# Expert stage fed by a gather through inverted slots, with the weight held in PSUM

## The chip, the cores and the metric

The kernel runs on one core of one Trainium2 chip. The metric is the device time of one execution in microseconds (us). Before the change the median of three runs is 1223.76 us (1223.28 to 1223.92).

## The reference

One transformer layer in fp32 on x of 2 sequences x 1024 tokens x 512 features.

```
x = x + attention(layernorm(x))       # 16 heads, 4 key/value groups, head size 128, rope, alibi,
                                      # tanh cap 30, causal, output projection + bo
xn = layernorm(x)
probs = softmax(xn @ router_w.T)      # 32 experts; top1_w, top1_idx = max, argmax
w = clip(round(weight / 0.5), -1, 1) * scale[:, None]
y = xn @ (w * expert_masks[e]).T      # e = the token's own expert
x = x + y * top1_w
```

Each token (row) goes through one expert only. There are 2048 tokens and 32 experts. An expert has its own mask of 512 x 512, applied to one shared ternary weight.

## The kernel before, in words

The program is written by hand for the engines TensorE (PE), VectorE (DVE), ScalarE (ACT), GpSimd (POOL) and SyncE (SP), each with its own instruction order; semaphores join them. The first part runs 32 heads (16 for each of two batches, `for h in range(HEADS)`). `steps(h)` lists each head's pieces: scores, `pv`, the rotation of the next q, the sum of probabilities (`sum`), and the output projection of the head before (`out`). `EXTRA` hangs the second normalization and the routing of batch 0 on heads 18 to 31. `steps(HEADS)` is what remains of head 31 after the loop, and `TAIL` holds the routing of batch 1: transposes (`r2`), router products (`lg`), transposed logits (`lt`), ranks (`rk`). Parts 0, 1 and 2 of the routing are 8 tiles of batch 0, and twice 4 tiles of batch 1; a tile is 128 tokens.

Routing gives each token an expert (`pick`, a one-hot over 32) and its rank among the tokens of that expert (`rank` on TensorE, `slots` on VectorE). Its slot is expert x 128 + rank. The row of a token is its normalized values (512), gate, expert, two token numbers, and x itself (512), 1028 floats in all.

Rows reach the experts through HBM. In heads 1 to 12, SP copies `empty_rows` over the table `rows_d` (4096 slots and 2048 more for overflow), 512 slots at a time. Batch 0's rows are put together in `early_rows` by two SP copies (L439, L440) once its slots are known. GpSimd sends every tile of rows to its slots by an indirect DMA (`send_row`, L1435), 8 tiles for batch 0 and 8 for batch 1 out of `late_rows`. Then SP reads 128 consecutive slots for each expert into one of six `row_in` buffers (L464).

The expert stage has 32 rounds. TensorE turns the rows of expert e+1 (4 transposes, L505 into `ctx_ps`), ScalarE copies them to `row_t` and converts the token numbers to `out_idx`, TensorE multiplies expert e (4 fp32 products of 128x512, two instructions each, L697) into one of four banks of `score_ps`. VectorE weights the mask of expert e+3 (L1210, mask by `weight_t`, 128x2048, both in SBUF) and then adds product times gate to x (L1255). GpSimd stores 128 rows by an indirect DMA (L1463) whose range check drops the empty slots. SP loads masks of 1 MB into 18 places, in groups as memory comes free, and later ones as experts finish; masks and row blocks share SP's queue.

`weight_t` is made ternary by three VectorE passes behind head 31 (L1201, L1203, L1205) and multiplied by the scale in the middle of the late routing (L1239). GpSimd splits the last `wo_in` (L1305) for head 31's output projection. If an expert has more than 128 tokens, an overflow loop behind the experts runs; it does not run here.

Of the kernel before, what the change touches and what calls it, by code (L numbers as in the profile page):

```python
# [9 lines left out]
ALU = mybir.AluOpType  # L10
ACT = mybir.ActivationFunctionType
AX = mybir.AxisListType
# [21 lines left out]
ACC, X1 = D + 4, D + 4  # L34
ROW = X1 + D
GATE, EXPERT, TOKEN = D, D + 1, D + 2

SLOTS = E * P
NO_TOKEN = 2 * B * T
CLEARED = 512  # L40
# [55 lines left out]
def steps(h):  # L96
# [17 lines left out]
    else:  # L114
# [6 lines left out]
PRELUDE = ([(-1, "q", 0), (-1, "k", 0), (-1, "q", 1), (-1, "k", 1)] + [(-1, "v", j) for j in range(NT // 2)])  # L121
TAIL = ([(HEADS, "r2", t) for t in range(NT, NT + 4)] + [(HEADS, "lg", 2), (HEADS, "r2", NT + 4), (HEADS, "lt", 2)]
        + [(HEADS, "r2", t) for t in range(NT + 5, TILES)]
        + [(HEADS, "rk", 1), (HEADS, "lg", 3), (HEADS, "lt", 3), (HEADS, "rk", 2)])
# [3 lines left out]
JOBS = PRELUDE + [(h, *s) for h in range(HEADS + 1) for s in steps(h) if s[0] in BANKED] + TAIL  # L128
# [47 lines left out]
ROW_BUFS, Y_BANKS, Y_BUFS = 6, 4, 4  # L176

def block_kernel(nc, x, w, wo, bo, cosines, sines, negslopes, reach_near, reach_far, ident_in, token_in, past_in,
                 expert_ids_in, earlier_in, empty_rows, router, weight, scale, masks, rows_d, x1_token_d, out):  # L180
    ctx = ExitStack()
    with ctx:
# [16 lines left out]
        def sem(name):  # L199
# [3 lines left out]
        acc = sb("acc", [P, TILES, ACC])  # L203
# [3 lines left out]
        tokens = sb("tokens", [P, TILES, 2])  # L207
        past = sb("past", [P, TILES])
# [12 lines left out]
        one_hot = sb("one_hot", [P, NT, E], BF16)  # L221
# [8 lines left out]
        slot_parts = sb("slot_parts", [P, 4, NT])  # L230
        slot_i = sb("slot_i", [P, TILES], U32)
# [51 lines left out]

        early_at = e0 + 3 * 8192
        early_rows = at(early_at, "early_rows", [P, NT, ROW])
# [7 lines left out]
        row_in = [sb(f"row_in{i}", [P, ROW]) for i in range(ROW_BUFS)]  # L293
        row_t = sb("row_t", [P, 2, D])
        y = [sb(f"y{i}", [P, D]) for i in range(Y_BUFS)]
        out_idx = [sb(f"out_idx{i}", [P, 1], U32) for i in range(Y_BUFS)]
# [4 lines left out]
        second = base + NT * ACC * 4  # L301
        free = [[e0 + 8192 * i for i in range(3)], [base, base + 8192], [after, after + 8192, second, second + 8192],
                [early_at + 8192 * i for i in range(4)], [e1 + 8192], [e2 + 8192 * i for i in range(4)]]
# [9 lines left out]
        y_ps = [score_ps[:, i // 2, i % 2 * 512:(i % 2 + 1) * 512] for i in range(Y_BANKS)]  # L313
# [5 lines left out]
        ones_set, tokens_in, numbered = sem("ones_set"), sem("tokens_in"), sem("numbered")  # L319
# [4 lines left out]
        wo_landed, wo_split_hi, wo_split_lo = sem("wo_landed"), sem("wo_split_hi"), sem("wo_split_lo")  # L324
        ln_step, ln_root, ln_normed = sem("ln_step"), sem("ln_root"), sem("ln_normed")
# [10 lines left out]
        rows_cleared, x1_stored = sem("rows_cleared"), sem("x1_stored")  # L336
        routing_in, l2_normed = sem("routing_in"), sem("l2_normed")
        route, route_exp = sem("route"), sem("route_exp")
        acc_copied, early_in = sem("acc_copied"), sem("early_in")
        rows_sent = [sem(f"rows_sent{i}") for i in range(B)]  # L340
# [3 lines left out]
        weighted, idx_set = sem("weighted"), sem("idx_set")  # L344
# [11 lines left out]
        x1_token_rows = x1_token_d.rearrange("(t p) n -> p t n", p=P)  # L356
        over = SLOTS // P

        PICK, SLOT = 8, (10, 8, 9)
# [3 lines left out]
        COUNTED = ROUTED[3] + 3  # L365
# [4 lines left out]
        def _(sp):  # L370
# [17 lines left out]
            for t in range(4):  # L388
                sp.dma_start(acc[:, t, 0:D], x_rows[0, :, t]).then_inc(x_in[t], 16)
            sp.dma_start(w_in[:, :], w_source(0)).then_inc(w_landed, 16)  # L390
            sp.dma_start(w_first[:, :], w_source(1)).then_inc(w_landed, 16)
            for half in range(2):
# [3 lines left out]
                if half == 0:  # L396
                    for t in range(4, NT):
                        sp.dma_start(acc[:, t, 0:D], x_rows[0, :, t]).then_inc(x_in[t], 16)
# [68 lines left out]
            for e in range(ROW_BUFS):  # L467
                load_rows(e)
# [1078 lines left out]
```

## Time and profile before

| | us |
|---|---|
| median of the runs | 1223.76 |
| profiled execution, its own time | 1224.74 |
| its span | 1222.8 |
| PE busy | 1118.8 (91%) |
| DVE busy | 940.3 (77%) |
| ACT busy | 651.6 (53%) |
| POOL busy | 848.2 (69%) |

Busy times and start times come from one execution, taken by the hardware profiler. Starts are counted from the start of the span. HBM read 106.77 MB and written 44.17 MB are counted over the span; the packets of all queues moved 124.64 MB. The end of a matmul is modelled, and the granted clock is a share of TensorE's full 2.4 GHz.

### The profile page before, as it was taken

The page shows a single profiled execution, that of the slowest core. Times are in us where ns is not written, and L with a number is a line of the kernel's source. Part 1 is how long each engine was busy: PE and PEld are TensorE (multiplying, and loading weights), DVE is VectorE, ACT ScalarE, POOL GpSimd, SP SyncE. Part 2 cuts the span into 40 slices and gives each one's busy share as a digit, 9 for nine tenths or more (in the row PEclk, how much of TensorE's full clock was granted, in tenths as well). Part 3 has the DMA queues.
Part 4 walks back from the last instruction along what each step waited for, and adds up shares of the span by engine and source line. Part 5 has one row for each costly group of instructions (what it writes and reads, how often), then busy time and mean ns, then how long its engine had stood idle before and what let it go on. Part 6 is the DMA issues. An engine that isn't in the chain of part 4 may idle for free. (4 is left out here: it accounts for less than half of the span.)

```text
span 1222.8 us, 15881 instructions
## 1 busy us (share of the span) xinstructions
PE 1118.8 (91%) x5519; PEld 890.7 (73%) x5519; DVE 940.3 (77%) x1262; ACT 651.6 (53%) x865; POOL 848.2 (69%) x822
## 2 busy tenths in 40 slices
PE   4979999999999998899999999999999987459996
PEld 3868888888888886788888888888787765124443
DVE  7668888885888996758888888589886689457773
ACT  3366666664665676555666666466576553212110
POOL 3398887785878885678888778687786546315553
PEclk9989999999999998999999999999999989769998
DMA  5022224314133200010200001100100029989951
GB/s 190 18 86 87 96 87 143 109 26 155 51 127 110 84 21 18 18 29 16 100 27 18 26 18 27 36 9 18 35 18 10 9 78 372 394 345 418 404 198 46
DMA packets 34255, 124.64 MB, mean 102 GB/s; under 512 B 5239, under 2 KB 5623, under 8 KB 29184
## 3 DMA queue, kind: packets, MB, share of 16 engines
q1 hardware_dynamic: 29168, 110.93, 25.6%
q0 software_dynamic: 4864, 12.63, 2.8%
q8 instruction: 45, 0.74, 0.3%
q14 instruction: 34, 0.28, 0.1%
q10 hardware_dynamic: 144, 0.07, 0.0%
HBM read 106.77 MB, written 44.17 MB: 123 GB/s over the span
## 5 line engine op out<-in xcount | busy, mean ns | idle before, releaser
L1344 POOL TENSOR_TENSOR psums<-psums,probs 128x512 f32<-128x512 f32 (+3 forms) x256 | 264.9, 1035 | 77.1 <-ACT probs L751 62.7
L748 ACT ACTIVATE probs<-probs 128x1024 f32<-128x1024 f32 (+1 forms) x160 | 155.9, 974 | 182.9 <-DVE probs L983 182.2
L989 DVE TENSOR_TENSOR p_lo<-probs,p_hi 128x1024 fp32r<-128x1024 f32 (+1 forms) x160 | 191.9, 1199 | 25.2 <-ACT p_hi L761 24.6
L1030 DVE SCALAR_TENSOR_TENSOR acc<-work,rinv,acc 128x512 f32<-128x512 f32 x248 | 179.7, 745 | 32.8 <-PE work L496 32.1
L761 ACT ACTIVATE p_hi<-probs 128x1024 fp32r<-128x1024 f32 (+1 forms) x160 | 155.0, 969 | 70.7 <-POOL probs L1334 52.0
L751 ACT ACTIVATE probs<-probs 128x1024 f32<-128x1024 f32 (+1 forms) x160 | 156.2, 976 | 5.2
L494 PE MATMUL work<-xt_hi,w_hi 128*128 128x512 f32 x320 | 130.2, 407 | 8.4 <-DVE xt_lo L1011 5.5
L494 PE MATMUL ctx_ps<-p_hi,v_hi 128*128 128x512 f32 (+3 forms) x384 | 131.5, 342 | 6.6 <-DVE p_lo L989 6.3
L494 PE MATMUL work<-wo_hi,ctx_hi 128*128 128x512 f32 x256 | 112.7, 440 | 23.3 <-DVE acc L1030 8.5
L494 PE MATMUL score_ps<-q_hi,k_hi 128*128 128x512 f32 (+3 forms) x384 | 133.6, 348 | 0.3 <-POOL k_lo L1322 0.3
L495 PE MATMUL ctx_ps<-p_lo,v_hi 128*128 128x512 f32 (+3 forms) x384 | 133.7, 348 | 0.0
L496 PE MATMUL score_ps<-q_hi,k_lo 128*128 128x512 f32 (+3 forms) x384 | 133.6, 348 | 0.0
L495 PE MATMUL score_ps<-q_lo,k_hi 128*128 128x512 f32 (+3 forms) x384 | 133.6, 348 | 0.0
L496 PE MATMUL ctx_ps<-p_hi,v_lo 128*128 128x512 f32 (+3 forms) x384 | 133.4, 347 | 0.0
L495 PE MATMUL work<-xt_lo,w_hi 128*128 128x512 f32 x320 | 126.6, 396 | 0.0
L496 PE MATMUL work<-xt_hi,w_lo 128*128 128x512 f32 x320 | 126.4, 395 | 0.0
L1463 POOL DMA_INDIRECT out_dram<-y,out_idx x32 | 65.5, 2048 | 83.8 <-ACT out_idx L894 47.6
L983 DVE SCALAR_TENSOR_TENSOR probs<-far,slopes,score_ps 128x512 f32<-128x512 f32 x128 | 89.9, 744 | 38.7 <-PE score_ps L496 36.8
L983 DVE SCALAR_TENSOR_TENSOR probs<-near,slopes,score_ps 128x1024 f32<-128x1024 f32 (+1 forms) x96 | 105.2, 1096 | 14.8 <-PE score_ps L496 12.7
L697 PE MATMUL score_ps<-mask,row_t 128*128 128x512 f32 x256 | 116.3, 598 | 0.0
L1330 POOL TENSOR_SCALAR_AFFINE_SELECT probs<-probs 128x256 f32<-128x256 f32 x96 | 41.9, 437 | 94.4 <-ACT probs L751 94.4
L1311 POOL TENSOR_TENSOR rope_a<-rope_a,rope_b 128x512 f32<-128x512 f32 x76 | 102.9, 1354 | 2.4 <-DVE rope_b L961 2.2
(151 smaller groups left out, 2444.0 us busy)
## 6 DMA issues: line engine op xcount, KB each, us to landing
mask<-masks_dram SPq DMA_DIRECT2D x32, 1024.0 KB, 15.4
rows_scratch<-empty_rows_dram SPq DMA_DIRECT2D x12, 2056.0 KB, 8.5
row_in<-rows_scratch SPq DMA_DIRECT2D x32, 514.0 KB, 8.3
w_in<-w_dram SPq DMA_DIRECT2D x45, 256.0 KB, 2.7
wo_in<-wo_dram SPq DMA_DIRECT2D x32, 256.0 KB, 2.7
early_rows<-acc SPq DMA_DIRECT2D x1, 2064.0 KB, 9.7
acc<-x_dram SPq DMA_DIRECT2D x8, 256.0 KB, 5.3
acc<-x_dram SPq DMA_DIRECT2D x1, 2048.0 KB, 8.4
```

Of the source, the lines that this page charges most:

```text
L494: mm(dst, lh, rh, start=first, stop=False, skip_group_check=skip)
L495: mm(dst, lh, rl, start=False, stop=False, skip_group_check=skip)
L496: return mm(dst, ll, rh, start=False, stop=last, skip_group_check=skip)
L697: last = mm(y_ps[e % Y_BANKS], row_t[:, e % 2, c * P:(c + 1) * P], mask[e % n_masks][:, c * D:(c + 1) * D], start=c == 0, stop=c == DC - 1)
L748: f(probs[:, s, 0:w_], probs[:, s, 0:w_], ACT.Tanh, scale=1.0 / (TANH_CAP * DH ** 0.5)).then_inc(tanhed, 1)
L751: f(probs[:, s, 0:w_], probs[:, s, 0:w_], ACT.Exp, scale=TANH_CAP).then_inc(exped, 1)
L761: f(p_hi[:, c % S_SLOTS, 0:w_], probs[:, c % P_SLOTS, 0:w_], ACT.Copy).then_inc(p_split_hi, 1)
L983: last = v.scalar_tensor_tensor(out=dst, in0=reach, scalar=slope, in1=src, op0=ALU.mult, op1=ALU.add)
L989: v.tensor_tensor(p_lo[:, s, 0:w_], probs[:, c % P_SLOTS, 0:w_], p_hi[:, s, 0:w_].bitcast(F32), ALU.subtract).then_inc(p_split_lo, 1)
L1030: v.scalar_tensor_tensor(out=to, in0=work[:, i % 2, :], scalar=rinv[:, t:t + 1], in1=tile, op0=ALU.mult, op1=ALU.add).then_inc(bank_read, 1)
L1311: p.tensor_tensor(rope_a[:, j % 2, :], rope_a[:, j % 2, :], rope_b[:, j % 2, :], ALU.add).then_inc(rope_sum, 1)
L1344: p.tensor_tensor(sums, sums, a, ALU.add).then_inc(p_added, 1)
```

## The change

The row table has 2048 rows in token order, normalized values and x side by side (1024 floats), and is written by plain DMAs. x of batch 0 goes there in head 17 as before, its normalized values in head 29, and batch 1's rows in two stores issued by ScalarE. No slot is cleared. Slots are inverted on chip: for each tile, a comparison of the ranks with 0 to 127 (`match_slot`) and the one-hot times token number and times gate (`match_value`) are multiplied on TensorE, and the sum over 16 tiles gives for each expert and slot the token (`slot_token`) and the gate (`slot_gate`). Empty slots get a number beyond the table. GpSimd gathers the rows of an expert by `slot_token`, with a range check that skips empty slots, and stores with the same index. The finished weight is written to PSUM (`weight_ps`, in place of `score_ps`), and products go to the two banks of `work`. The last split of wo moves from GpSimd to VectorE. The weight passes move behind the late norms. The masks have 18 places in groups of 7, 2, 4 and 5 (before 3, 2, 4, 4, 1 and 4).

```diff
-ACC, X1 = D + 4, D + 4
-ROW = X1 + D
+ROW = 2 * D
-ROW_BUFS, Y_BANKS, Y_BUFS = 6, 4, 4
+ROW_BUFS, Y_BANKS, Y_BUFS = 6, 2, 4
...
+           + [... (HEADS, "lg", 3), (HEADS, "lt", 3), (HEADS, "mt", 0), (HEADS, "mt", 1), (HEADS, "rk", 2),
+           (HEADS, "mt", 2)])
+        weight_ps = score_ps[:, :, :].rearrange("p a n -> p (a n)")
+        match_ps, total_ps = ctx_ps[:, 1, 0:2 * E], ctx_ps[:, 0, 0:E]
@@ sync
-                    sp.dma_start(rows_d[some], empty_rows).then_inc(rows_cleared, 16)
+                if h == L2_HEAD + 1:
+                    sp.wait_ge(l2_normed, NT)
+                    sp.dma_start(table[:, 0:NT, 0:D], acc[:, 0:NT, :]).then_inc(early_stored, 16)
-            sp.dma_start(early_rows[:, :, 0:ACC], acc[:, 0:NT, :]).then_inc(acc_copied, 16)
-            sp.dma_start(early_rows[:, :, X1:ROW], x1_token_rows).then_inc(early_in, 16)
             load_masks(len(free[0]))
+            sp.wait_ge(early_stored, 16)
             load_masks(len(free[1]))
+            sp.wait_ge(bank_filled, JOB[(HEADS, "out", 0)] + 1)
+            sp.dma_start(scale_t[:, :], scale).then_inc(scale_in, 16)
             sp.wait_ge(bank_read, EMPTIED[JOB[(HEADS, "out", NT - 1)]])
             load_masks(len(free[2]))
-            sp.wait_ge(rows_sent[0], 16 * NT)
+            sp.wait_ge(bank_filled, JOB[LOGITS_JOB[3]] + 1)
+            sp.wait_ge(late_stored, 32)
+            sp.wait_ge(row_landed[1], 16)
             load_masks(len(free[3]))
-                sp.dma_start(row_in[i][:, :], rows_d[e * P:(e + 1) * P]).then_inc(row_landed[i], 16)
+            load_masks(E - n_masks)
@@ tensor
+                pe.wait_ge(wo_split_last, 1)                 # project_out of the last head
+            def match(part):
+                first, n = ((0, NT), (NT, 4), (NT + 4, 4))[part]
+                if part < 2:
+                    pe.wait_ge(matched_pool, 2 * part + 2)
+                pe.wait_ge(matched_dve, 4 if part == 2 else 1)
+                for t in range(first, first + n):
+                    last = mm(match_ps, match_slot[:, t, :], match_value[:, t, :, :].rearrange("p a e -> p (a e)"),
+                              start=t == 0, stop=t == TILES - 1, skip_group_check=True)
...
+                    pe.wait_ge(route, COUNTED)               # turn_rows, e of 0 and 1
-                    last = mm(y_ps[e % Y_BANKS], row_t[:, e % 2, c * P:(c + 1) * P],
+                    last = mm(work[:, e % Y_BANKS, :], row_t[:, e % 2, c * P:(c + 1) * P],
@@ scalar
+            act.wait_ge(l2_normed, NT + 4)
+            nc.scalar.dma_start(table[:, NT:NT + 4, :], late_rows[:, 0:4, :]).then_inc(late_stored, 16)
...
+            act.wait_ge(l2_normed, NT + 6)
+            act.wait_ge(l2_normed_dve, 2)
+            nc.scalar.dma_start(table[:, NT + 4:TILES, :], late_rows[:, 4:NT, :]).then_inc(late_stored, 16)
             keep_logits(2)
-                f(out_idx[j][:, :], row_in[i][:, TOKEN:TOKEN + 1], ACT.Copy).then_inc(idx_set, 1)
@@ vector, slots
-                step(v.tensor_copy(rows[:, :, EXPERT], m))
+                if part == 2:
+                    for j, what in enumerate((tokens, gate)):
+                        v.tensor_tensor(match_value[:, own, j, :], one_hot[:, own, :], over_experts(what[:, own], n),
+                                        ALU.mult).then_inc(matched_dve, 1)
-                step(v.tensor_tensor(own, own, number, ALU.add))
-                step(v.tensor_tensor(away, past_, own, ALU.subtract))
-                step(v.scalar_tensor_tensor(out=away, in0=number, scalar=float(P), in1=away, op0=ALU.is_ge,
-                                            op1=ALU.mult))
-                step(v.tensor_tensor(slot_i[:, batch * NT + t0:batch * NT + t0 + n], own, away, ALU.add))
+                if part:
+                    own, n = (slice(0, NT + 4), NT + 4) if part == 1 else (own, n)
+                    v.tensor_tensor(match_slot[:, own, :],
+                                    number[:, own].rearrange("p (t a) -> p t a", a=1).to_broadcast([P, n, P]),
+                                    slot_ids[:, :].rearrange("p (a s) -> p a s", a=1).to_broadcast([P, n, P]),
+                                    ALU.is_equal).then_inc(matched_dve, 1)
@@ vector, behind head 31
-            (wait for weight_in and the three passes on weight_t)
+            dve.wait_ge(wo_split_hi, HEADS)
+            v.tensor_tensor(wo_lo[:, :], wo_in[:, :], wo_hi[:, :].bitcast(F32), ALU.subtract).then_inc(wo_split_last, 1)
...
-                v.tensor_tensor(mask[e % n_masks][:, :], mask[e % n_masks][:, :], weight_t[:, :], ALU.mult
+                v.tensor_tensor(mask[e % n_masks][:, :], mask[e % n_masks][:, :], weight_ps, ALU.mult
@@ vector, behind the norms of tiles 5 and 7
+            v.tensor_scalar(weight_t[:, :], weight_t[:, :], 2.0, 1.0, ALU.mult, ALU.min).then_inc(weight_step, 1)
+            v.tensor_scalar(weight_t[:, :], weight_t[:, :], -1.0, ROUND, ALU.max, ALU.add).then_inc(weight_step, 1)
+            v.scalar_tensor_tensor(out=weight_ps..., in0=weight_t..., scalar=ROUND, in1=scale_t...,
+                                   op0=ALU.subtract, op1=ALU.mult).then_inc(weight_step, 1)
             keep_logits((HEADS, "lt", 2), 0)
             pick(1, (HEADS, "lt", 2), 0, 4, 1)
             slots(1, JOB[(HEADS, "rk", 1)], 0, 4, 1)
-            v.tensor_tensor(w3, w3, scale_t..., ALU.mult)
             keep_logits((HEADS, "lt", 3), 4)
             pick(2, (HEADS, "lt", 3), 4, 4, 1)
             slots(2, JOB[(HEADS, "rk", 2)], 4, 4, 1)
+            dve.wait_ge(slots_matched, 1)
+            v.scalar_tensor_tensor(out=slot_token[:, :], in0=match_ps[:, 0:E], scalar=float(NO_TOKEN),
+                                   in1=spare[:, :].to_broadcast([P, E]), op0=ALU.add, op1=ALU.min).then_inc(placed, 1)
+            v.tensor_copy(slot_gate[:, :], match_ps[:, E:2 * E]).then_inc(placed, 1)
@@ gpsimd
-            split_wo(HEADS - 1)
-            (send_row of 16 tiles)
+            match(0)
             root(3, STEPS_3[0] - 4, slice(0, 4))
             root(3, STEPS_3[1] - 4, slice(4, NT))
+            match(1)
+            def gather(e):
+                if e >= ROW_BUFS:
+                    pool.wait_ge(y_added, e - ROW_BUFS + 1)
+                i = e % ROW_BUFS
+                p.indirect_dma_start(row_in[i][:, :], None, rows_d,
+                                     bass.IndirectOffsetOnAxis(ap=slot_token[:, e:e + 1], axis=0),
+                                     bounds_check=B * T - 1, oob_is_err=False).then_inc(row_landed[i], 16)
+            pool.wait_ge(x1_stored, 16)
+            pool.wait_ge(early_stored, 16)
+            pool.wait_ge(late_stored, 32)
+            pool.wait_ge(placed, 1)
+            for e in range(ROW_BUFS):
+                gather(e)
             for e in range(E):
-                pool.wait_ge(idx_set, e + 1)
                 pool.wait_ge(y_added, e + 1)
-                p.indirect_dma_start(out_rows, bass.IndirectOffsetOnAxis(ap=out_idx[j][:, :], axis=0), y[j][:, :],
+                p.indirect_dma_start(out_rows, bass.IndirectOffsetOnAxis(ap=slot_token[:, e:e + 1], axis=0), y[j][:, :],
                                      None, bounds_check=B * T - 1, oob_is_err=False).then_inc(y_out[j], 16)
+                if e + ROW_BUFS < E:
+                    gather(e + ROW_BUFS)
```

## Rows read from the trace of the kernel before

**Rows 1.** Table of windows: stretch, busy us of each engine (instructions), clock, DMA share, GB/s.

```profile
1020.00:1060.00 40.00, 29.20 (x128) 16.06 (x128) 30.28 (x76) 11.28 (x19) 20.72 (x18) 0.85 1.02 393
1060.00:1084.00 24.00, 0.00 (x0) 0.00 (x0) 4.62 (x10) 0.00 (x0) 4.07 (x5) 0.50 0.85 340
1086.40:1213.30 126.90, 125.40 (x377) 60.33 (x376) 88.02 (x62) 23.14 (x62) 64.55 (x31) 0.99 0.77 300
```

**Rows 2.** Chain of waits from 1065 us on: start us, us, what.

```profile
1065.47 15.08 DMA rows_scratch<-late_rows,slot_i
...
1080.93 4.49 DMA row_in<-rows_scratch
1085.46 1.11 PE ctx_ps L505 x4
1086.57 4.74 PE score_ps L697 x8
1091.32 0.44 PE ctx_ps L505 x4
1091.75 3.44 PE score_ps L697 x8
...
1213.20 0.76 DVE y L1255
```

**Rows 3.** Timeline of VectorE: start us, us, engine line, operation, [idle before, releaser].

```profile
1000.48 0.73 DVE L1081 COPY acc<-lowest 128x8 f32<-128x8 f32 x1
...
1022.26 1.36 DVE L1203 TENSOR_SCALAR weight_t<-weight_t 128x2048 f32<-128x2048 f32 x1
...
1047.98 0.29 DVE L1049 COPY expo<-work 128x128 f32<-128x128 f32 x1 [5.09 <-PE work L599]
...
1053.28 2.29 DVE L1239 TENSOR_TENSOR weight_t<-weight_t,scale_t 128x2048 f32<-128x2048 f32 x1
...
1059.50 0.29 DVE L1085 TENSOR_TENSOR picked<-work,one_hot 128x128 f32<-128x128 f32 x1
...
1060.73 0.16 DVE L1093 TENSOR_TENSOR slot_i<-slot_parts 128x4 uint32<-128x4 f32 x1
```

**Rows 4.** Timeline of TensorE in the late routing.

```profile
1055.23 0.43 PE L599 MATMUL work<-ident,late_logits_t 32*128 32x32 f32 x4 [0.68 <-ACT late_logits_t L797]
1058.13 0.23 PE L615 MATMUL work<-one_hot,earlier_bf 128*128 128x128 bf16 x1 [2.47 <-DVE one_hot L1065]
```

**Rows 5.** Timeline of GpSimd, and the group of L1463 (ns min/median/max).

```profile
1017.90 4.64 POOL L1344 TENSOR_TENSOR psums<-psums,probs 128x512 f32<-128x512 f32 x3
1022.50 2.24 POOL L1305 TENSOR_TENSOR wo_lo<-wo_in,wo_hi 128x512 fp32r<-128x512 f32 x1
...
1028.48 0.95 POOL L1435 DMA_INDIRECT rows_scratch<-early_rows,slot_i  x1 [0.30 <-issue]
...
1054.06 2.43 POOL L1435 DMA_INDIRECT rows_scratch<-late_rows,slot_i  x1 [13.06 <-DVE slot_i L1093]
...
L1463 POOL DMA_INDIRECT out_dram<-y,out_idx x32: 982/2200/2204, 1093.0 to 1214.8; - x32
```

**Rows 6.** Groups of VectorE by form: ns min/median/max, first and last start us, forms.

```profile
L983 DVE SCALAR_TENSOR_TENSOR probs<-near,slopes,score_ps x96: 733/1268/1282, 50.6 to 1013.6; 128x1024 f32<-128x1024 f32 x64, 128x512 f32<-128x512 f32 x32
L989 DVE TENSOR_TENSOR p_lo<-probs,p_hi x160: 680/1218/2303, 57.4 to 1019.0; 128x1024 fp32r<-128x1024 f32 x128, 128x512 fp32r<-128x512 f32 x32
L1210 DVE TENSOR_TENSOR mask<-mask,weight_t x32: 2279/2281/2292, 1080.6 to 1198.8; 128x2048 f32<-128x2048 f32 x32
```

**Rows 7.** Waits (total, times, longest us), SP's issues, and landing of row_in after 1140.

```profile
ACT w_hi L731 <- DMA w_in<-w_dram: 1.1, 3, 0.4
SPq L381 <- POOL wo_lo L1305: 494.6, 31, 33.3
...
1005.33 9.08 SPq L386 DMA_DIRECT2D mask<-masks_dram  x5
1037.86 17.04 SPq L386 DMA_DIRECT2D mask<-masks_dram  x9
...
DMA to landing us min/median/max: 3.4/8.2/16.6
```

More of the change, by code:

```diff
@@ L229, in block_kernel @@
         lowest = sb("lowest", [P, TILES])
-        slot_parts = sb("slot_parts", [P, 4, NT])
-        slot_i = sb("slot_i", [P, TILES], U32)
+        number = sb("number", [P, TILES])
+        gate = sb("gate", [P, TILES])
+        slot_ids = sb("slot_ids", [P, P])
+        slot_token = sb("slot_token", [P, E], U32)
+        slot_gate = sb("slot_gate", [P, E])
         counts = sb("counts", [P, E])
@@ L616, in rank @@
                           skip_group_check=True)
-                for t in range(first):
-                    last = add(one_hot[:, t:t + 1, :], 0, n)
+                for t in range(first % NT):
+                    last = add(one_hot[:, first - 1 - t:first - t, :], 0, n)
                 for t in range(n - 1):
@@ L716, in _ @@
                         for c in range(DC):
-                            last = mm(y_ps[0], row_t[:, 0, c * P:(c + 1) * P], mask[0][:, c * D:(c + 1) * D],
+                            last = mm(work[:, 0, :], row_t[:, 0, c * P:(c + 1) * P], mask[0][:, c * D:(c + 1) * D],
                                       start=c == 0, stop=c == DC - 1)
@@ L1070, in slots @@
             def slots(part, i, t0, n, batch):
-                tiles = slice(t0, t0 + n)
+                tiles, own = slice(t0, t0 + n), slice(batch * NT + t0, batch * NT + t0 + n)
                 found, rest = picked[:, tiles, :], logits_x[:, tiles, :]
-                m = lowest[:, batch * NT + t0:batch * NT + t0 + n]
-                past_ = past[:, batch * NT + t0:batch * NT + t0 + n]
-                rows = acc[:, tiles, :] if batch == 0 else late_rows[:, tiles, :]
-                number, own, away = (slot_parts[:, j, tiles] for j in (0, 3, 2))
@@ L1082, in slots @@
                 dve.wait_ge(bank_filled, i + 1)
[L1083 to L1086 removed]
+                v.tensor_tensor(found, work[:, i % 2, 0:n * E].rearrange("p (t e) -> p t e", t=n), one_hot[:, own, :],
+                                ALU.mult).then_inc(bank_read, 1)
@@ L1438, in _, with match @@
-            pool.wait_ge(rows_cleared, 16 * ((SLOTS + B * T) // CLEARED))
-            pool.wait_ge(route, ROUTED[1])
-            pool.wait_ge(acc_copied, 16)
-            pool.wait_ge(early_in, 16)
-            for t in range(6):
-                send_row(t)
+            def match(part):
+                first, n = ((0, NT), (NT, 4))[part]
+                own = slice(first, first + n)
+                pool.wait_ge(route, ROUTED[part + 1])
+                for j, what in enumerate((tokens, gate)):
+                    p.tensor_tensor(match_value[:, own, j, :], one_hot[:, own, :],
+                                    what[:, own].rearrange("p (t a) -> p t a", a=1).to_broadcast([P, n, E]), ALU.mult
+                                    ).then_inc(matched_pool, 1)
```

246 lines of the change are left out of this document (98 added, 148 removed).

## The prediction, made before the changed kernel was run

> **What bounds the kernel now.** I read the table of windows first. From 1060 to 1084 us TensorE does nothing at all, its clock stands at 0.50, and the DMA engines are nearly full [rows 1]. From 1086.4 to 1213.3 it is busy 125.4 of 126.9 us at clock 0.99: the expert stage is bound by TensorE [rows 1]. The chain of waits says what the hole is made of: the last scatter of rows takes 15.08 us from its issue to landing, a first row block is read back in 4.49 us, two sets of four transposes follow, and the first product starts at 1086.57 [rows 2]. An expert costs TensorE 0.44 us of transposes and 3.44 us of products, 3.87 us in all; only the first, at the low clock, has 4.74 us of products [rows 2]. So a microsecond is worth its full price where it brings the first product nearer, and nothing where it eases another engine beside the products. The hole is the place to look, then whether the new feed of the expert stage keeps a pace of 3.87 us.
>
> **What goes and costs nothing to lose.** Twelve clears of the row table ran in heads 1 to 12. Over the whole kernel only 1.1 us of waiting is put down to the loads of w_in beside which they ran [rows 7], and TensorE was not what waited. I give their absence 0. The 32 index conversions on ScalarE go too; that engine waits for TensorE in this stage: 0. SP gets a wait in head 29, for the last norm of head 28, and a 2 MB store behind it; the next loads of wo and w queue behind both, but SP waits 494.6 us over the kernel for GpSimd's splits of wo alone [rows 7], so it runs far ahead: 0.
>
> **Head 31 and its end.** In the first ranking (part 0) VectorE loses the copy at L1081 (0.73 us) and the four slot steps of L1089 to L1093, 0.20 us from one start to the next [rows 3]. They stand ahead of work that a head waits for, in a head where the chain passes through several engines: at least 0, at most 1.6 us; I take -1.0, since the chain goes through this very place.
> At the end of the head GpSimd splits the last wo_in in 2.24 us, ending at 1024.74, and only then can the last output projection run [rows 5]. That split moves to VectorE, where L989's shortest, with as many columns, is 0.68 us [rows 6], and which no longer does its three weight passes here. GpSimd's three additions ahead of it took 4.64 us beside those passes [rows 5], that is 1.5 each, and the sum of probabilities on TensorE waits for them. With both gone the first projection starts with the sums instead of behind the split: 0 to -0.9, taken -0.5. What is late next is those sums.
>
> **The late normalization and picks.** The weight passes now stand behind the two VectorE norms. There the engine waits 5.09 us for the turned logits, until 1047.98 [rows 3]. Two passes like L1203 (1.36 us) and one that writes PSUM make 1.36 + 1.36 + 2.33 = 5.1 us. The third is priced from L1210, 2.28 us, plus the 0.05 us by which L983 with a PSUM operand exceeds L989 without one at 1024 columns [rows 6]. The hole covers them but for 0.1 us; behind them queue the logits' copy, the picks and, on TensorE, ranking part 1. If they run as slowly as two passes of 2.0 us it costs 1.3. Taken +0.1.
> ScalarE now waits for the norms and issues two stores ahead of its logits copy, behind which the turned logits queue. It stands waiting for TensorE there, and SP issued nine masks in 17.04 us with their waits [rows 7], so an issue is at most 1.9 us: 0, and uncovered at most that each. The stores are 4.2 MB beside four masks of 4.2 MB, which SP starts at 1037.86 [rows 7]. At the 393 GB/s of [rows 1] these 8.4 MB take 21 us, to 1059, ahead of the first gather below. The nine masks before them start where SP's first five did, at 1005.33 [rows 7]; with the weight they are 10.5 MB, 27 us, through by 1032, since the 4.2 MB of copies to early_rows and the 4.2 MB of early scatters are gone.
> In slots part 1 the pass L1239 (2.29 us) and the small slot steps go; the comparison over 12 tiles (128x1536) comes. At L1210's 2.28 us for 2048 columns [rows 6] it is about 1.75 us. VectorE is then ready near 1054, while the turned logits 3 come at 1055.66 [rows 4]: 0, and if the comparison had no cover +1.75 less 2.3, still below nothing.
>
> **From the last pick to the first gather.** One_hot of part 2 is ready just ahead of TensorE's ranking at 1058.13 [rows 4]. Six small passes follow on VectorE (sum, reciprocal, two multiplies for the values, multiply and sum on the ranks), five like L1085's 0.29 with gaps of 0.03 and one of 0.2: 1.8 us. A 128x512 comparison takes 0.68, as L989's shortest [rows 3, 6]: 1060.6. Four products of 64 columns follow. The nearest rows are four transposes, 0.43 us for the small ones of L599 and 1.11 at the low clock [rows 2, 4]; I take 0.9 with the hand-over, 1061.5. One small pass makes slot_token, 1061.8. Before, slot_i was ready at 1060.89 [rows 3], so this is +0.9. The twelve earlier products (parts 0 and 1) start at 1055.66, when TensorE has 2.5 us free until the ranking at 1058.13 [rows 4]. At 0.28 us each they take 3.3 us; the ranks are wanted only at 1059.3, so +0.2. Bounds for this whole stretch: +0.5 to +2.5. GpSimd starts an issue 0.8 us behind its index: slot_i of part 1 stood just ahead of L1239 at 1053.28, the issue is at 1054.06 [rows 3, 5]. Without the earlier gains that is 1062.8; with -1.0 - 0.5 + 0.1 it is 1061.4.
>
> **The first product.** No gather is in the trace. The fastest reading of a row block on SP's queue landed in 3.4 us [rows 7]; under load it was up to 16.6. No mask is in flight here, since SP holds its next masks until row block 1 has landed. I take 3.8 us, with GpSimd's own 0.98 in it: the first transposes at 1065.2. The second gather is 0.98 + 0.30 us behind; its transposes start at 1066.5 and take 1.11, so the first product is at 1067.6. The masks it needs are weighted in VectorE's time from 1062.5: two of 2.33 us, ready at 1067.2. The term: 1067.6 - 1086.6 = -19.0. Its bounds are -14 (landing of 8 us) and -20.
> The Trainium skill, DMA: Bandwidth & Descriptors, section Anatomy of one DMA, gives a DMA issued by GpSimd about 2.0 us plus its bytes at 436 GB/s. By that a full 512 KB block would take 3.2 us, and the sum would be an estimated 0.6 us lower; no run here shows such a gather yet.
>
> **The expert stage.** With 32 experts and no stall it is 4.74 + 31 x 3.875 = 124.9 us. Before, it was from 1086.57 to the last addition at 1213.20 [rows 2], 126.6. The difference is TensorE's waits near 1160, when row blocks queued with the masks. Bytes left for this stage are 19 masks (20 MB), 8.4 MB of gathered and 4.2 MB of stored rows, 33 MB in 125 us or 260 GB/s, under the 393 shown [rows 1]: -1.7 (0 to -1.7).
> What must keep pace. VectorE: 2.33 + 0.76 = 3.1 us of 3.87 [rows 2]. With two product banks instead of four, product e needs the addition of e-2, which has a whole expert's 3.87 us: 0. GpSimd has now two DMA instructions for each expert. The row of L1463 has 0.982 as its shortest and 2.200 as its median: 2.20 beside VectorE's mask passes, 0.98 once these are over [rows 5]. Earlier, an L1435 beside additions that read PSUM took 0.95 [rows 5], and one beside L1239, with both inputs in SBUF, took 2.43 [rows 3, 5]. With the weight in PSUM I take 0.98, so 2 x (0.98 + 0.30) = 2.6 us of 3.87. If the delay stayed it would be 5.0 us.
> The end, from the last product's end to the end of the span, holds the same addition and the same kind of scatter: 0.
>
> **The sum.** -19.0 - 1.7 = -20.7 us. The profiled execution took 1224.74 us with a span of 1222.80; it becomes 1204.0 with a span of 1202.1. The median of the runs is 1 us lower than the profiled one (1223.76), so 1203.3.
>
> **The rivals.**
> 1. GpSimd stays slow beside the mask passes. For it speaks that every L1463 in the stage but the last four has 2.2 us; against it, the 0.95 beside PSUM readers [rows 5]. Pairs of 5.0 us: gather 31 is issued 26 pairs after the first addition (1072.4), at 1202.4; landing 3.8, turning, products and end (0.4 + 0.6 + 3.4 + 9.6) bring the span to about 1220, the time to 1221. Chance 0.08.
> The Trainium skill, SBUF — State Buffer, section Who interferes with whom, says that a VectorE instruction with at most one SBUF input outside the two-port modes does not contend with GpSimd. By that rule this case is out; the trace so far agrees (0.95 against 2.43 us).
> 2. The rows come late to the start: the stores land behind the masks, or a gather takes 8 us as the scatters in the loaded stage did. Price 4 to 9 us, time 1208 to 1212. For it: the median landing of 8.2 us [rows 7]; against: the masks held back. Chance 0.13.
> 3. Slower: the range check makes the gather itself dear. Half of the 4096 slots are empty, and GpSimd has to test each. From 5.1 us for a pair of gather and scatter on, row 31 comes so late that nothing is won; a gather of 4.0 us beside a slowed scatter (4.3 + 2.5 = 6.8 us a pair) would give 1072.4 + 26 x 6.8 + 17.8 = 1267 us of span, some 1268. Against it: L1463 has the same check over the same number of indices and takes 0.98. Chance 0.04.
> 4. The hole is shorter but the gain is lost in part before it: the value and comparison products at the low clock, the weight passes at 2 us, no gain in head 31. Each is in the bounds above, together +3 to +4: 1207. Chance 0.10.
>
> **How the numbers follow.** The forecast itself has 0.65. The likeliest time is 1203.3. Its own bounds reach from 1200 (the head gains whole, the quick landing) to 1207. The range goes on through rivals 2 and 4 and toward the first: 1199.5 to 1216. About 0.2 per cent (2.4 us) is what a measurement here can tell from no change; only rival 1 with a slower start reaches it. Faster 0.94, same 0.02, slower 0.04.
>
> **What would show it.** In the windows, the stretch without any TensorE work between ranking and experts falls from 25 us to about 6; in the chain, gathers stand where the scatter and the reading stood. L1463's successors and the gathers show about 0.98 us each, the weighting of a mask 2.33; the experts' starts are 3.87 us apart from first to last. The span's total traffic falls by about 40 MB. It is wrong if GpSimd is seen busy without gaps beside the products, if the first gather waits for a store, or if the first product starts after 1073.

## The result and the profile after

The changed kernel takes 1220.99 us (median of 20 runs, 1216.29 to 1224.02); the kernel before takes 1223.76 us (20 runs, 1218.9 to 1228.48). The ratio is 0.9979 with a 95% interval of 0.9969 to 0.9989: faster by about 0.2%, where 1.7% was forecast. The profiled execution has a span of 1220.7 us.

The chain of waits of the changed kernel around the experts' start and in their ninth round (start us, us, what):

```profile
1062.41 0.66 issue
...
1064.88 5.83 DMA row_in<-rows_scratch,slot_token
1070.75 1.11 PE ctx_ps L490 x4
1071.87 5.81 PE work L698 x8
...
1092.24 14.79 DMA row_in<-rows_scratch,slot_token
1107.07 0.66 PE ctx_ps L490 x4
```

The scatter of 15.08 us and the reading back [rows 2] are gone, and the first product starts at 1071.87 instead of 1086.57. But the chain now passes through a gather again in the middle of the stage, and there it takes 14.79 us.

Windows of the changed kernel, in the columns of [rows 1]:

```profile
1065.28:1068.58 3.30, 0.70 (x4) 0.72 (x4) 3.30 (x3) 0.00 (x0) 2.58 (x3) 0.50 0.52 133
1080.00:1100.00 20.00, 20.00 (x63) 9.86 (x62) 15.36 (x11) 2.98 (x5) 10.58 (x12) 1.00 1.02 407
1100.00:1140.00 40.00, 29.34 (x87) 13.06 (x86) 20.64 (x15) 4.18 (x7) 15.29 (x15) 1.00 0.87 314
1140.00:1210.00 70.00, 69.48 (x213) 33.88 (x211) 46.90 (x34) 10.15 (x17) 31.48 (x31) 1.00 0.35 111
```

Between 1100 and 1140 us TensorE works 29.34 of 40 us. The granted clock is 1.00 (2.4 GHz), so this is waiting and no throttle. The DMA share is 0.87, not 1.02 as just before: the gathers are late while some of the 16 engines have nothing to do. In the first line, from 2.0 to 5.3 us behind the issue of the first gather, only gathers are under way, and they occupy 0.52 of the engines.

The kernel before had no such waits between the same times, at a higher rate, and only 1.3 us of them in its whole stage:

```profile
1100.00:1140.00 40.00, 40.00 (x124) 19.68 (x123) 30.76 (x21) 8.34 (x22) 22.56 (x11) 1.00 1.02 418
```

The transposes of a round's rows on TensorE show the pace:

```profile
1089.13 0.60 PE L490 MATMUL ctx_ps<-ident,row_in 128*128 128x128 f32 x4
1093.00 0.60 PE L490 MATMUL ctx_ps<-ident,row_in 128*128 128x128 f32 x4
...
1107.07 0.66 PE L490 MATMUL ctx_ps<-ident,row_in 128*128 128x128 f32 x4 [1.54 <-DMA row_in<-rows_scratch,slot_token]
1112.99 0.66 PE L490 MATMUL ctx_ps<-ident,row_in 128*128 128x128 f32 x4 [1.83 <-DMA row_in<-rows_scratch,slot_token]
1119.06 0.66 PE L490 MATMUL ctx_ps<-ident,row_in 128*128 128x128 f32 x4 [1.98 <-DMA row_in<-rows_scratch,slot_token]
```

It is 3.87 us from one expert to the next until 1097, then 4.6 to 6.2 us, then 3.87 again from 1140 on.

GpSimd and VectorE did what was expected of them. The gathers (L1457) and stores (L1470) are shown by group: count, ns least, median and most, us from first to last. The line between them is the landing of the gathers.

```profile
L1457 POOL DMA_INDIRECT row_in<-rows_scratch,slot_token x32: 990/1017/1250, 1063.3 to 1189.6; - x32
DMA to landing us min/median/max: 4.0/6.1/22.8
L1470 POOL DMA_INDIRECT out_dram<-y,slot_token x32: 982/1021/1029, 1079.3 to 1211.1; - x32
```

The moved VectorE passes in the timeline of the same kernel:

```profile
1042.91 1.22 DVE L1228 TENSOR_SCALAR weight_t<-weight_t 128x2048 f32<-128x2048 f32 x1
1044.16 1.23 DVE L1230 TENSOR_SCALAR weight_t<-weight_t 128x2048 f32<-128x2048 f32 x1
1045.42 2.30 DVE L1233 SCALAR_TENSOR_TENSOR score_ps<-weight_t,scale_t 128x2048 f32<-128x2048 f32 x1
1048.48 0.29 DVE L1049 COPY expo<-work 128x128 f32<-128x128 f32 x1 [0.76 <-PE work L586]
...
1052.79 1.76 DVE L1090 TENSOR_TENSOR match_slot<-number,slot_ids 128x1536 f32<-128x1536 f32 x1
```

A store has 1.02 us where it had 2.20 [rows 5], and VectorE still waits 0.76 us for the logits behind its weight passes, of the 5.09 it waited before [rows 3].

Where the 2.1 us between the two profiled spans come from, by four points: turned logits 3 on TensorE, first product, start of the last addition, end (the timeline puts the first product 0.2 us before the chain):

| stretch | before | after | difference |
|---|---|---|---|
| start to turned logits 3 | 1055.2 | 1055.7 | +0.5 |
| to the first product | 31.1 | 15.9 | -15.2 |
| to the last addition ("the stage") | 126.8 | 137.9 | +11.1 |
| to the end of the span | 9.6 | 11.2 | +1.6 |

### The profile page after: what moved, and what is told of

Its sections match the earlier page's. It is cut to its first block and busy times, and to the rows that moved or that the text cites. A ratio compares the mean times of both kernels' runs of the same rounds, so it can differ in the third digit from the quotient of the medians.

```text
span 1220.7 us, 15855 instructions
## 1 busy us (share of the span) xinstructions
PE 1125.6 (92%) x5551; PEld 896.1 (73%) x5551; DVE 939.0 (77%) x1250; ACT 646.8 (53%) x833; POOL 831.2 (68%) x839
## 2 busy tenths in 40 slices
DMA packets 31150, 84.63 MB, mean 69 GB/s; under 512 B 6871, under 2 KB 7383, under 8 KB 26848
## 5 line engine op out<-in xcount | busy, mean ns | idle before, releaser
L989 DVE TENSOR_TENSOR p_lo<-probs,p_hi 128x1024 fp32r<-128x1024 f32 (+1 forms) x160 | 192.6, 1204 | 25.0 <-ACT p_hi L763 24.5
L698 PE MATMUL work<-mask,row_t 128*128 128x512 f32 x256 | 117.4, 603 | 0.0
L480 PE MATMUL work<-wo_lo,ctx_hi 128*128 128x512 f32 x256 | 102.2, 399 | 0.0
```

The source lines that it names most:

```text
L480: mm(dst, lh, rl, start=False, stop=False, skip_group_check=skip)
L698: last = mm(work[:, e % Y_BANKS, :], row_t[:, e % 2, c * P:(c + 1) * P], mask[e % n_masks][:, c * D:(c + 1) * D], start=c == 0, stop=c == ...
L989: v.tensor_tensor(p_lo[:, s, 0:w_], probs[:, c % P_SLOTS, 0:w_], p_hi[:, s, 0:w_].bitcast(F32), ALU.subtract).then_inc(p_split_lo, 1)
```

## Experiments

Theory A, formed on the windows above: an expert has 64 tokens on average and 128 slots, and its tokens fill the slots from 0 up, that is partitions 0 to about 63. A transfer over 128 partitions is divided among the 16 DMA engines by partition, and passing over the empty slots removes work only from those engines that serve the upper partitions. The others carry as much as before, and they are the ones that end last. The Trainium skill, DMA: Bandwidth & Descriptors, section The descriptor swizzle, gives the division: engines 0 to 7 for partitions 0 to 63, engines 8 to 15 for the rest. By it a gather of ranks 0 to 63 uses half of the engines; the share of 0.52 with only gathers under way agrees. The profile does not list the engines one by one, so it is the experiments that have to tell.

Theory B: the engines are full in sum (masks, rows, stores), and where rows lie does not matter.

**Ranks spread over the partitions.** One table of the changed kernel altered:

```diff
+PART = np.arange(P)
+RANK_AT = ((PART >> 6) + 2 * ((PART >> 2) & 7) + 16 * (PART & 3) + 64 * ((PART >> 5) & 1)).astype(np.float32)
-        "slot_ids_in": spread * np.arange(P, dtype=np.float32)[None, :],
+        "slot_ids_in": spread * RANK_AT[None, :],
```

> The changed kernel with one table altered: rank r of an expert goes to a partition such that successive ranks alternate between the two halves and then among groups of four partitions, instead of partition r. The same rows, bytes and instructions. Then spreading ends the waits of TensorE between 1100 and 1140: stage of products 125 to 127 us instead of 137.6, gathers land within 7 us under load, time near 1208 (1206 to 1211). Theory B (volume): the engines are full in sum, placement does not matter: 1221 within 2 us.

Measured: 1208.9 us, ratio to the kernel before 0.9884 (0.9867 to 0.9900). The stage has 129.0 us. Windows of this kernel, the first again with only gathers under way:

```profile
1065.81:1069.01 3.20, 1.09 (x4) 0.72 (x4) 3.20 (x3) 0.28 (x1) 2.58 (x3) 0.50 0.73 199
1100.00:1140.00 40.00, 37.02 (x112) 17.44 (x111) 27.79 (x19) 5.38 (x9) 19.37 (x19) 1.00 0.95 365
```

The first gathers, with the same rows and bytes, now occupy 0.73 of the engines instead of 0.52, and TensorE works 37.02 of the 40 us that had 29.34. Nothing but the partition of a rank differs, so B falls as the main cause. The time was as expected, and two numbers were missed: the stage kept 4 us of waits (129.0 us, not 125 to 127), and gathers under this load still landed in 11.5 us (median of those issued from 1085 to 1140), not within 7.

**No slot passed over.** Empty slots read a real row:

```diff
-    ... "rows_scratch", (B * T, ROW) ...
+    ... "rows_scratch", (B * T + P, ROW) ...
+                    sp.dma_start(rows_d[B * T:B * T + P, 0:D], acc[:, 0, :]).then_inc(early_stored, 16)
+                    sp.dma_start(rows_d[B * T:B * T + P, D:ROW], acc[:, 1, :]).then_inc(early_stored, 16)
-                                     bounds_check=B * T - 1, oob_is_err=False).then_inc(row_landed[i], 16)
+                                     bounds_check=B * T + P - 1, oob_is_err=False).then_inc(row_landed[i], 16)
```

> The changed kernel with the gather's bound raised by 128 and 128 more rows in the table, so that an empty slot reads a real row of 4 KB (the store still drops it): no slot is passed over, 8.4 MB more are read. Theory A: the added rows lie on partitions 64 and up, on the engines that were idle: time as the changed kernel's, 1221 within 3 us. Theory B: 8.4 MB at about 400 GB/s are 21 us of transfer, of which the loaded stretch of 14 experts gets nearly half: slower by 8 us or more, 1229 up. If the skipping itself cost time (one small packet for each skipped slot), it would be faster than 1221.

Measured: 1218.81 us, ratio 0.9975 (0.9964 to 0.9987), beside 0.9979 of the changed kernel, as theory A expected. The profile's page has 93.53 MB instead of 84.63. Windows of this kernel:

```profile
1063.89:1067.19 3.30, 0.65 (x3) 0.68 (x4) 3.30 (x3) 0.00 (x0) 2.59 (x3) 0.50 0.94 261
1100.00:1140.00 40.00, 29.85 (x88) 13.38 (x87) 21.20 (x15) 4.19 (x7) 15.20 (x16) 1.00 1.00 404
```

With only gathers under way, again 2.0 to 5.3 us behind the first issue, the share rises from 0.52 to 0.94 and the rate from 133 to 261 GB/s; between 1100 and 1140 it rises to 1.00 and 404 GB/s, and TensorE's work stays as it was (29.85 against 29.34 us). The rows that the range check spares cost nothing when they are read: they ride on engines that idle otherwise. So passing over slots, taken alone, brings nothing here.

This kernel also raises a question that theory A does not answer. Per expert it moves what the kernel before moved, with rows in the same partitions: one mask, 128 rows read, some 64 stored. Yet the kernel before kept TensorE busy (40.00 of 40 us, stage 126.8 us), and this one does not (stage 137.0 us). The issues between 1100 and 1140 us, first of the kernel before, then of this one (count, KB, median us to landing):

```profile
mask<-masks_dram SPq DMA_DIRECT2D x11, 1024.0 KB, 13.7
row_in<-rows_scratch SPq DMA_DIRECT2D x11, 514.0 KB, 10.2
```

```profile
mask<-masks_dram SPq DMA_DIRECT2D x7, 1024.0 KB, 11.2
row_in<-rows_scratch,slot_token POOLq DMA_INDIRECT x8, 18.9
```

In the kernel before the row blocks stood among the masks in SP's queue and landed sooner than they did. In this one the gathers come from GpSimd beside SP's masks, and the gathers are the late ones. A gather is also issued later, behind the store: 2.9 us after the end of an expert's products, where SP issued a row block after 0.8 us. Which of these it is, or whether reading scattered rows adds to it, no run tells.

**Masks paced.** In the changed kernel:

```diff
-            load_masks(len(free[3]))
-            load_masks(E - n_masks)
+            for e in range(loaded[0], E):
+                sp.wait_ge(y_done, e - 12)
+                load_masks(1)
```

> The changed kernel, but each of the last 19 masks is held back until expert e-12 is done, instead of five at once and then one for each place freed; so no backlog of masks lies before the gathers, and a mask still has nine experts' time. Both theories A and B expect the waits of TensorE to shrink: stage 125 to 130 us, time 1208 to 1213. By A the busy half needs 12 packets of 0.16 us and 8 of 0.31 us for each expert, 4.4 us of 3.87, which six rows in advance absorb over 19 experts (10 us of 15). If instead the gather is slow in itself (its landing near 15 us without a backlog), 1221 stays.

Measured: 1214.19 us, ratio 0.9933 (0.9915 to 0.9951), stage 134.9 us. Between 1100 and 1140 the share is hardly different (0.88 against 0.87) and TensorE still waits:

```profile
1100.00:1140.00 40.00, 34.36 (x105) 16.06 (x105) 25.36 (x18) 5.38 (x9) 16.63 (x18) 1.00 0.88 320
```

The time came just outside the expected 1208 to 1213, and the stage well outside. The backlog of masks is a part of the cause, the smaller one; the six rows in advance did not cover the shortfall, so either my 4.4 us of work for a busy engine and expert or my 15 us of cover was too favourable. In this stretch the masks landed in 8.1 us and the gathers in 15.5 (medians), so without a backlog too it is the gathers that give way.

**Paced, and nothing stored.** To test the sum of the busy half, the stores were taken out of the paced kernel. It leaves out the storing of the results:

```diff
-                                     None, bounds_check=B * T - 1, oob_is_err=False).then_inc(y_out[j], 16)
+                                     None, bounds_check=0, oob_is_err=False).then_inc(y_out[j], 16)
```

> e3_paced (ranks not spread), with the range check of the 32 stores of y set to 0, so that each passes over every row but token 0's. It leaves out the storing of the results; gathers, masks and arithmetic are unchanged. It tests the sum for the busy half of the engines. With stores an expert gives each busy engine 8 gathered packets, 4 stored and 8 of masks: more than its 3.87 us in e3_paced, where TensorE waited 10.4 us between experts. Without stores it is 8 x 0.16 + 8 x 0.31 = 3.8 us: by theory A the waits fall to 0 to 3 us and the stage to 125 to 128 us instead of 134.9, time 1205 to 1209. If what makes gathers late is the gather itself (its scattered reads or its order behind masks), the stores do not matter: waits of 8 us or more, 1212 up.

Measured: 1203.98 us, ratio 0.9830 (0.9796 to 0.9865), stage 124.7 us, both just below what was expected; no wait of TensorE between experts.

```profile
1100.00:1140.00 40.00, 40.00 (x124) 19.72 (x123) 30.73 (x21) 5.97 (x10) 21.37 (x22) 1.00 0.97 345
```

Gathers issued from 1085 to 1140 landed in 6.6 us (median) instead of 15.3. The gathers and masks were untouched; it is enough to take the third load off the same engines. The gather is not slow in itself. The stores are also the gathers' neighbours in GpSimd's queue, so this run does not separate the engines from the queue.

**Spread and paced.** Both edits together:

> Both the spread ranks of e1_spread and the paced masks of e3_paced. With the rows over all 16 engines an expert asks each for 6 packets of rows and 8 of its mask, about 3.5 us of 3.87, and with no backlog of masks nothing is late: by theory A the stage has no wait of TensorE left (4.74 + 31 x 3.875 = 124.9 us, up to 126), the time is 2 to 4 us below e1_spread's 1208.9. If the waits left in e1_spread (near 1098 to 1121) come from something other than the backlog, it is e1_spread's time.

Measured: 1206.13 us, ratio 0.9848 (0.9827 to 0.9870), stage 125.0 us, the sum without any stall. This is the fastest complete version, 1.5% below the kernel before. Windows:

```profile
1064.00:1067.30 3.30, 1.09 (x4) 0.72 (x4) 3.30 (x3) 0.11 (x1) 2.58 (x3) 0.50 0.73 193
1100.00:1140.00 40.00, 40.00 (x127) 19.89 (x126) 29.94 (x21) 6.03 (x11) 21.23 (x21) 1.00 1.00 380
```

More is moved between 1100 and 1140 than in the changed kernel (380 against 314 GB/s), and TensorE does not wait.

**The fourth group of masks early.** The edit, in the spread kernel and in the changed one:

```diff
             sp.wait_ge(late_stored, 32)
-            sp.wait_ge(row_landed[1], 16)
             load_masks(len(free[3]))
```

> e1_spread, but the five masks of the fourth group are loaded as soon as the late rows are stored, not behind the landing of row block 1. Theory A: the transfers that ran in the hole of the kernel before come back into the hole; the first product is 1 to 2 us later (4 row packets take turns with mask packets of 0.31 us), the waits of the stage (about 3 us) go: 1206 to 1209. If the first rows lose more to the masks than is won later, 1210 or more.

> The changed kernel (ranks not spread) with the same edit as e6_spread_early. Theory A: 8 row packets on each busy engine take turns with masks, so the first product is 2 to 4 us later; the five masks no longer lie before the stage's gathers, whose waits fall from 12.7 us to about 8: 1217 to 1220. If volume alone decided, the whole backlog of 13 us would be gone from the stage and the time near 1210.

Measured: spread 1210.46 us, ratio 0.9889 (0.9871 to 0.9906), stage 125.4; not spread 1218.63 us, ratio 0.9954 (0.9937 to 0.9972), stage 130.7. The first transposes of the two kernels (spread, then not spread), from their timelines:

```profile
1068.98 1.09 PE L489 MATMUL ctx_ps<-ident,row_in 128*128 128x128 f32 x4 [9.89 <-DMA row_in<-rows_scratch,slot_token]
1072.09 1.11 PE L489 MATMUL ctx_ps<-ident,row_in 128*128 128x128 f32 x4 [2.03 <-DMA row_in<-rows_scratch,slot_token]
```

```profile
1069.91 1.09 PE L489 MATMUL ctx_ps<-ident,row_in 128*128 128x128 f32 x4 [10.18 <-DMA row_in<-rows_scratch,slot_token]
1073.65 1.12 PE L489 MATMUL ctx_ps<-ident,row_in 128*128 128x128 f32 x4 [2.65 <-DMA row_in<-rows_scratch,slot_token]
```

TensorE waits 9.89 and 10.18 us for the first row block, where the changed kernel has 5.63. What the stage wins (129.0 to 125.4, and 137.9 to 130.7) is paid for at the start: counted from the turned logits the first product comes 7.7 us later than in the spread kernel and 5.4 us later than in the changed one, where 1 to 2 and 2 to 4 were expected. In the spread kernel nothing is won (0.9889 against 0.9884); it is the case named as the other one, 1210 or more. Not spread it nets some 0.25%, with intervals that just touch.

The runs also correct the picture of the old hole. In the kernel before, four masks landed in it, between 1063.8 and 1074.9, and 14 masks were in place when its first product ran; the changed kernel had 13. What differs is how many are asked for at the start of the stage: two at 1083.4 in the kernel before, five from 1070.8 on in the changed one, before both go on with one for each expert.

**The weight in SBUF again**, in the spread kernel:

```diff
-            v.scalar_tensor_tensor(out=weight_ps.rearrange("p (c n) -> p c n", c=DC),
+            v.scalar_tensor_tensor(out=weight_t[:, :].rearrange("p (c n) -> p c n", c=DC),
-                v.tensor_tensor(mask[e % n_masks][:, :], mask[e % n_masks][:, :], weight_ps, ALU.mult
+                v.tensor_tensor(mask[e % n_masks][:, :], mask[e % n_masks][:, :], weight_t[:, :], ALU.mult
```

> The kernel e1_spread with the finished weight in SBUF again (the last pass writes weight_t, the mask passes read it there). If a VectorE pass with both inputs in SBUF holds up GpSimd's DMA instructions, each takes about 2.2 us instead of 1.0, a pair with gaps 5.0 us instead of 2.6, above the 3.87 us of an expert; row 31 comes late and the time is 8 to 16 us above e1_spread's. If GpSimd merely overlaps its waits, it is e1_spread's time within 1.5 us.

Measured: 1210.93 us, ratio 0.9908 (0.9895 to 0.9921), 0.2% above the spread kernel, with intervals that just touch. Timeline of GpSimd in this kernel, and two mask passes of VectorE:

```profile
1058.54 3.20 POOL L1457 DMA_INDIRECT row_in<-rows_scratch,slot_token  x1 [8.16 <-DVE slot_gate L1246]
1062.05 1.65 POOL L1457 DMA_INDIRECT row_in<-rows_scratch,slot_token  x1 [0.31 <-issue]
...
1078.47 2.23 POOL L1470 DMA_INDIRECT out_dram<-y,slot_token  x1 [0.31 <-issue]
1081.01 1.03 POOL L1457 DMA_INDIRECT row_in<-rows_scratch,slot_token  x1 [0.30 <-issue]
1082.34 2.24 POOL L1470 DMA_INDIRECT out_dram<-y,slot_token  x1 [0.30 <-issue]
```

```profile
1077.52 2.28 DVE L1203 TENSOR_TENSOR mask<-mask,weight_t 128x2048 f32<-128x2048 f32 x1
...
1081.39 2.28 DVE L1203 TENSOR_TENSOR mask<-mask,weight_t 128x2048 f32<-128x2048 f32 x1
```

The loss of 8 to 16 us did not come; it is about 2 us, and the runs cannot tell that from the 1.5 us of the other case. The delay is real, but it strikes one of the two instructions. The store at 1078.47 is issued 0.95 us into a mask pass and ends 0.90 us behind that pass, after 2.23 us. The gather at 1081.01 is issued before the next pass and takes 1.03 us. A pair has 2.23 + 0.31 + 1.03 + 0.30 = 3.87 us, just the pace of TensorE. What remains is at the start, where four mask passes follow one another: the first gather takes 3.20 us instead of 1.25, the next three 1.65 to 1.89 instead of 1.0. By the Trainium skill, SBUF — State Buffer, section Who interferes with whom, a VectorE instruction with two SBUF inputs contends with a GpSimd instruction that reads SBUF, and the port pair that they share is an exclusive lock. The store agrees. The mask pass at 1081.39, which starts while the gather runs, has its usual 2.28 us, so there the second is not seen to wait; the measurement decides.

**The kernel before once more**, for the heads:

> The kernel before, profiled once more, for the 32 heads that both kernels share. In four of six profiles so far the stretch from 470 to 560 us ran at a granted clock below 1.00 for longer, and the heads ended 2 to 4.7 us later. If that is an execution's own chance, the kernel before may show either; if the change causes it, it shows the short stretch again (head 16's end near 549 us). No difference of time is expected.

Measured: 1222.65 us in its one execution. Windows of the first profile of the kernel changed, and of this one (clock in the third column from the end):

```profile
500.00:530.00 30.00, 26.75 (x121) 22.10 (x120) 20.52 (x29) 13.45 (x19) 17.80 (x19) 0.89 0.08 21
```

```profile
500.00:530.00 30.00, 26.77 (x117) 21.89 (x116) 21.08 (x29) 14.04 (x18) 18.03 (x18) 0.89 0.06 18
```

The profile of the kernel before that stands ahead of the prediction had clock 1.00 in that stretch, and so had the SBUF kernel above, with the changed heads. So both kernels show the longer stretch at the low clock and both show the short one: it is an execution's own chance. In the two profiles of the kernel before it moved the last pass of head 31 (L989) from 1019.00 to 1021.25 us; by the turned logits the two were level again (1055.2 and 1055.3). Terms are therefore compared here by stretches and not by starts.

The same profile gives the spread of a stretch. Its stage has 124.8 us where the first profile had 126.8, its way from the turned logits to the first product 31.0, and its end 9.6.

## Why the prediction was wrong, point by point

- **The expert stage, "-1.7 (0 to -1.7)": the step that failed.** It was +11.1 (+13.1 against the second profile of the kernel before, whose 124.8 us left nothing to win). The text counted 33 MB in 125 us, 260 GB/s, against 393, and took from it that no gather would be late. Both averages were wrong to take. Over time: the 19 masks left are all loaded in the first half of the stage (SP's last issue is at 1140), so an expert of that half asks for 1.05 MB of mask, 0.26 of gathered and 0.13 of stored rows in 3.87 us, 372 GB/s. Over the engines: gathered and stored rows fall on one half of them. The two one-factor experiments and their joint one give the shares: stage 137.9 as it is, 134.9 paced, 129.0 spread, 125.0 both. Of what can be won back, placement is the main part.
- **What that does not explain** is why the kernel before, with its rows in the same partitions and more bytes, was not held up. Its row blocks shared SP's queue with the masks; the prediction moved them to GpSimd and priced the move only in GpSimd's time. That the change of queue is part of the +11.1 is argued from the landings above and not tested.
- **The bounds of that term** reached only to zero; the text gave the pace a check on VectorE, banks and GpSimd, which all held, and none on a busy engine. A gather of 64 rows that lie together was priced like 128 rows over all partitions.
- **The hole, -19.0 (bounds -14 to -20).** From first product to first product it is -14.7, inside the bounds. Counted from the turned logits it is -15.2 where the text had about -17.6. The gather took 4.56 us to the transposes (1063.32 to 1067.88) instead of 3.8, and the second row block came 2.87 us behind the first instead of 1.3. With ranks spread the stretch has 13.7 us instead of 15.9, so nearly all of the missing 2.4 us is placement again.
- **Heads and late routing, -1.0 - 0.5 + 0.1.** The last turned logits start at 1055.2 and 1055.3 in two profiles of the kernel before, and at 1053.8 on the mean of nine that have the changed heads (1050.9 to 1056.3): -1.5. The size would agree with the text's -1.4, but single executions differ by up to 5 us, so the gain is not shown.
- **From pick to gather, +0.9 and +0.2.** slot_token ends at 1062.26 with the logits 0.5 us later than before, 1.37 us later than slot_i did [rows 3], so +0.9. The twelve early products took 2.89 us and cost nothing that shows.
- **The stores at the start** did not hold the gathers: GpSimd's wait before its first gather ends with slot_gate, not with a transfer.
- **The end, 0.** It has 11.2 us instead of 9.6, in every variant that stores rows 11.0 to 11.3, and 9.8 in the one that does not. The last store lands 2.6 us behind its issue as before, and it is behind this landing that 7.1 us pass instead of 5.4. The variant without stores still has 6.7 there, so the stores are not the reason. What it is stays open.
- **Rival 1 (GpSimd's delay)** was rightly set aside, but its price was wrong: pairs take 3.9, not 5.0 us. Rival 3's dear gather did not come: 1.02 us. **Rival 2** named late gathers, but only at the start, with masks held back; they came in the middle, where they were not held back. **Rival 4**'s losses ahead of the gathers do not show. A rival "the gathers starve beside the masks in the loaded half" was missing.
- **The signs of being wrong** that the text named (GpSimd without gaps, a gather waiting for a store, a first product after 1073) all stayed away, and traffic fell by the 40 MB forecast (124.64 to 84.63 MB). The sign that spoke was among those of being right: the starts of the experts are not 3.87 us apart throughout. A slip of the sum, 1203.3 where its terms give 1203.1, changes nothing.

The median moved less than the profiles' sum of the stretches that the change governs (-15.2 + 11.1 + 1.6 - 1.5 = -4.0, measured -2.8); with the second profile's stage it would be -2.0, so the rest is within what two executions differ by.

## What to carry to other kernels

When a transfer skips part of its rows, ask which DMA engines those rows lay on. Bytes saved on engines that were not last save no time, and a table that spreads the live rows over the partitions costs nothing and was worth 1%. Set the demand for transfers against the engines in the busiest stretch and on the busiest engine, not over a stage. And when a transfer that an engine waits for moves to another queue, ask what it now has to share with: here the row blocks had stood in one queue with the masks and kept pace, and as gathers from another queue they came late while masks needed much later kept landing. That this is a cause is argued here and not tested.

## What the runs showed of the hardware that was not expected

- Gathers whose valid rows lay in partitions 0 to 63 occupied 0.52 of the 16 engines at 133 GB/s when nothing else was under way, the same rows spread over the partitions 0.73 at 199 GB/s, and all 128 rows 0.94 at 261 GB/s. The first transposes came 4.6 us behind the first issue with 64 rows in one half and with all 128.
- In the loaded stretch the landing of gathers of 0.26 MB rose to 22.8 us (median 18.8 of those issued between 1100 and 1140) while the share of all engines was only 0.87.
- A GpSimd DMA instruction issued during a VectorE pass with two SBUF inputs took 2.24 us, and one issued ahead of such a pass 1.03; the pass itself took 2.28 us both times.
